# Moving graph 1's adjacency work earlier in the start-up of a graph-convolution and attention kernel

### What is the reference?

```python
x, adj                                  # (16, 512, 256), (16, 512, 512) float32

def gcn(x, adj, W, b):
    return adj @ (x @ W) + b

h = relu(gcn(x, adj, W1, b1))
h = relu(gcn(h, adj, W2, b2))
x = layernorm(x + gcn(h, adj, W3, b3))

q, k, v = heads(x @ Wq.T + bq), heads(x @ Wk.T + bk), heads(x @ Wv.T + bv)   # 8 heads of 32
scores = (q @ k.T) * 32 ** -0.5 * (adj + adj)
ctx = merge(softmax(scores) @ v)
out = layernorm(x + ctx @ Wo.T + bo)
```

### What was edited?

Three tables of iteration -1 change. VectorE's turns of graph 1's four adjacency tiles move from pairs 4, 4, 7, 8 to pairs 1, 1, 2, 4. ScalarE's and GpSimd's splits of them move from pairs 4 and 8 to pairs 4 (tiles 0, 1, 2) and 5 (tile 3). Of the first aggregation job, AX, TensorE makes chunks 0 and 1 in pair 6, in front of K0 and Q0, and chunks 2 and 3 in pair 10; before, it made chunk 0 in pair 6 and 1 to 3 in pair 10.

```diff
@@ SECOND
     5: [(1, X_T, 0, 1), (1, X_T + 1, 0, 1)],
-    6: [(2, AX, 0, 1)],
+    6: [(2, AX, 0, 2)],
     7: [(1, K0, 0, 1), (1, Q0, 0, 1)],
     8: [(1, V, 0, 1)],
-    10: [(2, AX, 1, 4), (2, AX + 1, 0, 1)],
+    10: [(2, AX, 2, 4), (2, AX + 1, 0, 1)],
     11: [(2, AX + 1, 1, 4)],
@@
-FIRST_TURNS = {4: ((2, 0), (2, 1)), 7: ((2, 2),), 8: ((2, 3),)}
+FIRST_TURNS = {1: ((2, 0), (2, 1)), 2: ((2, 2),), 4: ((2, 3),)}
 SECOND_TURNS = {1: ((2, 0),), 2: ((2, 1),), 3: ((2, 2),), 4: ((2, 3),), 13: ((3, 0),), 15: ((3, 1),)}
 TURNS = {2: ((2, 2),), 3: ((2, 3),), 13: ((3, 0),), 15: ((3, 1),)}
-FIRST_SPLITS, SPLITS = {4: (0, 1), 8: (2, 3)}, {6: (0, 1, 2), 7: (3,)}
+FIRST_SPLITS, SPLITS = {4: (0, 1, 2), 5: (3,)}, {6: (0, 1, 2), 7: (3,)}
```

### What does the profiler show before the change?

One profiled execution on the slowest core, in us unless ns is written; L12 is line 12 of the kernel. 1 busy time (PEld: TensorE's weight loads), 2 busy tenths in 40 slices (PEclk: granted clock), 3 DMA queues, 4 the chain that ended last, 5 costly groups with the idle time before them and its releaser, 6 DMA issues.

```text
span 1121.4 us, 29965 instructions
## 1 busy us (share of the span) xinstructions
PE 1096.9 (98%) x10529; PEld 968.4 (86%) x10529; DVE 877.5 (78%) x2310; ACT 813.6 (73%) x1824; POOL 499.7 (45%) x1070
## 2 busy tenths in 40 slices
PE   8799999999999999999999999999999999999997
PEld 7688898988989888898988988888898988989875
DVE  3558787787878778787787878777887787877898
ACT  4257777777777877778777777776777777776785
POOL 3326264361734526254361734626254362633243
PEclk9999999999999999999999999999999999999999
DMA  6496968959697695877949787695977949576560
GB/s 170 83 154 108 151 114 118 157 105 158 106 139 136 108 156 108 135 139 113 171 91 150 120 133 133 111 157 108 140 130 116 154 107 158 108 108 112 96 133 20
DMA packets 270467, 140.50 MB, mean 125 GB/s; under 512 B 193384, under 2 KB 229360, under 8 KB 270320
## 3 DMA queue, kind: packets, MB, share of 16 engines
q1 hardware_dynamic: 270320, 138.60, 73.7%
HBM read 51.52 MB, written 15.73 MB: 60 GB/s over the span
## 4 chain that ended last, share of the span: by engine, by line
PE 81%; DVE 9%; issue 4%; ACT 4%; POOL 2%; DMA 0%; SPq 0%; DVEq 0%; POOLq 0%; ACTq 0%
PE job L669 35%; PE turn L813 15%; PE score L792 9%; PE ctx_ps L841 8%; PE job L743 8%; PE ctx_ps L669 4%; DVE probs L1072 2%; PE ctx_ps L851 2%; DVE stats L1217 2%; DVE y L1164 1%; ACT probs L941 1%; DVE y L1209 1%; ACT probsT L926 1%; POOL adjT_l L1372 1%; DMA adj_in<-in_adj 0%
## 5 line engine op out<-in xcount | busy, mean ns | idle before, releaser
L941 ACT ACTIVATE probs<-probs,shift 128x512 f32<-128x512 f32 x512 | 366.3, 717 | 76.5 <-POOL shift L1335 76.3
L1072 DVE CUSTOM_DVE_ANT_0 probs<-score,mask 128x512 f32<-128x512 f32 x512 | 332.0, 686 | 85.9 <-PE score L792 85.9
L1335 POOL TENSOR_SCALAR shift<-rowmax 128x1 f32<-128x1 f32 x512 | 110.9, 222 | 450.1 <-DVE rowmax L1072 447.5
L926 ACT ACTIVATE probsT<-turn 128x512 f32<-128x512 f32 x368 | 216.1, 587 | 93.0 <-PE turn L813 93.0
L813 PE MATMUL turn<-ident,probs 128*128 128x128 f32 x1984 | 261.0, 273 | 5.8 <-ACT probsT L926 3.3
L813 PEld LDWEIGHTS turn<-ident,probs 128*128 128x128 f32 x1984 | 226.6, 140 | 27.4 <-issue 7.2
L792 PE MATMUL score<-k_stack,q_stack 128*128 128x512 f32 x496 | 175.8, 434 | 0.2
L841 PEld LDWEIGHTS ctx_ps<-probsT,v_use 128*32 128x32 f32 x4064 | 106.8, 110 | 23.2 <-issue 22.9
L841 PE MATMUL ctx_ps<-probsT,v_use 128*32 128x128 f32 x4064 | 124.8, 274 | 0.0
L1201 DVE TENSOR_TENSOR prod_l<-job,prod_h 128x512 fp32r<-128x512 f32 x96 | 65.0, 690 | 59.1 <-ACT prod_h L968 58.3
L941 ACT ACTIVATION_READ_ACCUMULATOR probs<-probs,shift 128x1 f32 x512 | 97.7, 191 | 0.0
(11 more groups left out here) (155 smaller groups left out, 2521.3 us busy)
## 6 DMA issues: line engine op xcount, KB each, us to landing
mask<-in_adj SPq DMA_DIRECT2D x64, 256.0 KB, 4.3
k_stack<-k_h SPq DMA_DIRECT2D x62, 256.0 KB, 5.6
k_stack<-k_l SPq DMA_DIRECT2D x62, 256.0 KB, 8.4
adj_in<-in_adj SPq DMA_DIRECT2D x240, 64.0 KB, 2.6
q_stack<-q_h SPq DMA_DIRECT2D x60, 256.0 KB, 11.3
q_stack<-q_l SPq DMA_DIRECT2D x60, 256.0 KB, 12.0
x_in<-in_x SPq DMA_DIRECT2D x16, 512.0 KB, 14.3
out<-y SPq DMA_DIRECT2D x64, 128.0 KB, 3.5
```

The lines of the kernel that those rows point to most:

```text
L926: act.activation(probsT[:, turned_place(g, k), :], turn_bank(g, k)[:], ACT.Copy).then_inc(copied_act, 1)
L941: act.activation(ring, ring, ACT.Exp, bias=shift[:, k % 8:k % 8 + 1], scale=SCORE_SCALE, accum_out=rowsum[:, step // 2 % 2, column:column ...
L1072: dve.tensor_tensor_reduce(probs[:, soft(b, i), :], score_ps[i % 2][:], mask[:, t, :], 1.0, float(np.finfo(np.float32).min), ALU.mult, ALU ...
L1335: pool.tensor_scalar(shift[:, h:h + 1], rowmax[:, h:h + 1], -SCORE_SCALE, None, ALU.mult).then_inc(shift_ready, 1)
```

### How fast was the old version?

| what | value |
|---|---|
| median of 3 runs | 1123.5 us (1122.01 to 1124.97) |
| profiled execution, its own time | 1123.22 us |
| its span in the trace | 1121.4 us |
| mean granted TensorE clock | 0.997 |
| TensorE (PE) busy | 1096.9 us, 98% |
| VectorE (DVE) busy | 877.5 us, 78% |
| ScalarE (ACT) busy | 813.6 us, 73% |
| GpSimd (POOL) busy | 499.7 us, 45% |
| chain that ended last | PE 81%, DVE 9%, issue 4%, ACT 4%, POOL 2% |

### Did it help?

About level: a run takes 0.17% more time than it did.

The changed kernel takes 1124.49 us (median of 20 runs, 1123.09 to 1127.67), the kernel before 1122.67 us (median of 20, 1121.32 to 1124.97). The ratio is 1.0017, with a 95% interval of 1.0011 to 1.0023, so the change made the kernel slower: by 1.8 us between the medians, by 1.9 us by the ratio. In a second comparison, on another chip, the ratio was 1.0013 (1.0005 to 1.0022). One of the 30 executions of the kernel before there was a slow one of 5081.95 us, and it is left out of every figure.

The account below looks back on a forecast made before the run. TensorE was taken as the bound, busy 98% of the span. Of 1.61 + 0.31 + 1.70 = 3.6 us removed, 0.7 to 2.0 us would reach the scores; a 1.2 us gain gave 1122.3 us, range 1119.8 to 1124.5.

Parts of the forecast that it names:

- the waits for adjacency tiles go: Between about 35 and 64 us, before the first scores: TensorE's waits of 1.61 and 0.31 us for tiles 2 and 3 vanish.
- the drop at 56 us goes and gives 1.70 us: Behind the waits for tiles 2 and 3: four slices of lowered granted clock vanish, saving 1.70 us of TensorE's time.
- keys and queries come at their old time within 0.2 us: Before the first scores: two chunks and three warming transposes end at about 47.8 us, keys having begun at 47.6 us.
- The two chunks: Before the keys, from 45.1 us: two aggregation chunks fill the old wait of 1.49 us and take 2.4 us.
- the transfers cap the gain: At the second score: head 1's q stacks land at 62.3 to 63.6 us, so only 0.7 to 2.0 us is gained.
- a new drop may come and cancel the gain: At the new wait of about 2 to 3 us before the scores: a clock drop may cost another 1.7 us.
- The way named as the strongest to a slower kernel: Chunks hold keys back 0.5 us, stacks land as late, clock drops during first steady keys and supports: about 1124.8 us.

### Why was the prediction wrong?

The forecast was 1122.3 us, a gain of 1.2 us; measured is a loss of 1.8 us, 1124.49 us. That lies just inside the top of the range given, but on the other side of no change.

**The main cause.** The change takes 3.4 us of waiting out of TensorE's way between 46 and 56 us, but the first scores wait for transfers that start with the keys, so the same time comes back as a wait in front of the scores: 2.95 and 0.87 us. Behind it the granted clock fell to 0.50, the lower of its two levels, while TensorE had work to do again. From the second to the third score the changed kernel took 11.70 us with a drop of 3.4 us and 12.61 us with one of 6.8 us; with the second aggregation chunk put back behind the values it took 11.42 us, with a drop of 3.4 us. With the new waits filled by warming transposes (whose results nothing reads), and nothing else altered, it was 10.14 and 10.21 us in two traces without a drop. So the new wait by itself makes no score later, and the drop behind it costs 1.3 to 2.5 us. In the kernel before, an execution without a drop also took 10.14 us (63.99 to 74.13). Another, with a drop that came ahead of the scores, was 1.1 us later at the third score. Two traces of each kernel have the third score at 76.02 and 76.92 us against 75.22 and 74.13 us, on average 1.80 us later. Against the execution of the kernel before that had no drop, 0.33 us of the delay is there at the second score, from the later keys, and 1.56 and 2.47 us come behind it.

What comes after the third score does not add to this: from its start to the end of the span it is 1045.8 to 1046.7 us in all six traces without added transposes. In the three traces with transposes added it is 1047.8 to 1051.7 us: they lost time later on, so their totals do not show the drop's price; it is read from the start alone. The mean granted clock of all runs points the same way: 0.9965 over 31 runs against 0.9983 over 29, and 0.0018 of 1123 us is 2.0 us. No run of the changed kernel was above 0.998, while 14 of the 29 of the kernel before were at 0.999 or 1.000, too high for a drop of 3.4 us, which takes 0.0015. So the drop came in some executions before and, as far as these figures tell, in all or nearly all after.

The Trainium skill, "TensorE: Matmul & The Clock Gate", section "What's actually happening", has the array's clock at either 1.2 or 2.4 GHz, released by activity. The traces agree: whole slices stand at 0.50 or 1.00.

**That the waits for adjacency tiles go: right.** The changed kernel has no TensorE wait on the low parts.

**That the drop at 56 us goes and gives 1.70 us: wrong.** A second trace of the kernel before has the same waits (1.61 us among them) and no drop. One trace's drop was taken as a fixed cost of the kernel. Where that drop did come it cost 1.1 us at the third score and not 1.70, since TensorE would otherwise have waited 0.92 us for head 1's transfers.

**That keys and queries come at their old time within 0.2 us: wrong, 0.38 us late.** The sum let the early splits on GpSimd run beside VectorE's normalisation for nothing. Each of the last two normalisations took 1.35 us instead of 0.41, one for each split of 1.27 us:

```profile
42.99 1.26 POOL L1372 TENSOR_TENSOR adjT_l<-adj_in,adjT_h 128x512 fp32r<-128x512 f32 x1
43.05 1.35 DVE L1235 TENSOR_SCALAR xn<-y,mv,rstd 128x256 f32<-128x256 f32 x1 [0.61 <-POOL rstd L1368]
```

TensorE's last transposes of the features started 1.36 us later (45.73 against 44.37), and two chunks and three warming transposes behind them ended past the old start of the keys. With all splits put behind the features, and both chunks behind the values, the two normalisations took 0.74 us and the keys started at 46.14 us; with only the second chunk put back the keys started at 47.63 instead of 47.97 us.

Two more things in that step were wrong. The two chunks were put at 2.4 us; they took 1.46 us (46.26 to 47.72), because the rows' durations of 0.39 us overlap and most of the six matmuls start 0.23 us apart. It is luck that this made up for most of the features' delay, and that the keys were off by no more than 0.38 us. And the keys before were said to begin when VectorE's split of the features ended. In the two kernels where TensorE did wait for that split, the keys started 0.84 us after it began (45.30 to 46.14 and 46.79 to 47.63), so before the change the features were ready by about 47.0 us, an estimate from 46.19 + 0.84. What held the keys until 47.59 us was TensorE itself, with the chunk that had waited 1.49 us and the warming transposes. With unslowed normalisations the early adjacency could have brought the keys forward by about 0.5 us, by the same estimate; no run tried just that.

The Trainium skill, "SBUF — State Buffer", section "SBUF: two separate sides", says that GpSimd and a VectorE operation in a two-port mode share a port pair that is held for a whole instruction, so that the one that comes second is blocked. The traces agree in the order: the split started at 42.99 us, the normalisation at 43.05 us, and it ended 0.15 us after the split did. That is less than the 0.41 us that a normalisation takes alone, so by these records it was held for most of the split and not for all of its own work.

**That the transfers cap the gain: right, but mis-sized.** The forecast let 0.7 to 2.0 us through, by a landing 4.4 to 5.7 us after the last issue for head 1. The second score starts 6.0 us after that issue (58.29 to 64.32). With keys at their old time it starts at 63.97 to 64.00 us, in one trace each of three kernels (the kernel before, the same with its waits filled, and the changed kernel with the second chunk back). The forecast set 64.26 us against the landing, but that is the start of the first of two scores in one row; the second started at 64.49 us in that trace. So 0.5 us at most could pass there, and nothing in an execution of the kernel before without the drop.

**That a new drop may come and cancel the gain: the right mechanism with too small a weight.** It was one possible deduction of 1.7 us; with hardly a gain to cancel, it was the whole result. The way named as the strongest to a slower kernel (keys held back, stacks as late, clock down behind the scores, 1124.8 us) is what happened, to 0.3 us.

**Left open:** how often exactly the drop comes in each kernel (traces of two executions each; the other runs have only their mean clock), why waits of 1.98 and 0.85 us before the first scores brought no drop in the one trace with the splits behind the features, and what TensorE waits for in the "issue" waits of 2 to 3 us near 1084 us that the two kernels with warming transposes added showed.

### What carries over to other kernels?

Before a wait of the busiest engine is removed, find what sets the next point where it must stop; if a transfer does, the wait only moves, and where it stands decides what the clock drop behind it costs. To gain here, the thing to move was the start of that transfer: with the features and keys put first, the keys came 1.8 us earlier than in the changed kernel and the second score 1.9 us. Even that gave 1122.39 us against 1123.02 us for the kernel before, a difference that the interval does not tell from nothing. Read a row of several overlapping matmuls by their starts, not by the sum of their durations. Take at least two traces before a clock drop in one is entered in a sum.

### What did the runs show of the hardware?

- GpSimd's splits (1.27 us) beside VectorE's normalisations stretched these from 0.41 to 1.35 us each.
- A drop to half the clock lasted 3.4 us in four traces and 6.8 us in one. The kernel before had one in one execution and none in another, with the same waits of 1.61 and 0.31 us in front of it.
- The same 3.4 us at half the clock cost 1.3 and 1.6 us behind the point where TensorE waits for transfers, and 1.1 us in front of it.
- TensorE can stand 2.04 and 2.95 us on "issue" alone. Of two executions of one kernel, the one with the wait of 2.95 us and a drop behind it took 1128.03 us, the one without 1124.05 us.
